# Graph attention with a pre-norm: the normalised rows are formed in a transposed copy of x

## The edit

- The host hands over a second input, xT, x transposed per batch into four chunks of 128 features on the partitions.
- The row statistics of a pair of batches (mean and 1/deviation, two numbers a row) are stored to DRAM and loaded back, spread over all 128 partitions. GpSimd subtracts the mean from xT and multiplies by 1/deviation, both in place. ScalarE and VectorE make the high and the low part from that tile in SBUF, no longer from bank c.
- VectorE's row normalisation and TensorE's transposes stay for batches 0 and 1 alone. Statistics are taken eight batches ahead instead of five; the high and low parts are still made five ahead.
- x, xT and adj are loaded for two batches in one DMA. The weights are loaded from ScalarE's queue.
- The sum with x is written in place into the ring of x tiles, and stored from there; `y` is gone. The store of a batch is issued behind the block moves, not ahead of them.

```diff
-LEAD = 5
+LEAD = 8
+AHEAD = 5
...
+    row_stats = nc.dram_tensor("row_stats", (2, 2, P, 2), F32).ap()
...
+        spread = sb("spread", [P, 2, 2, P, 2])
+        xTs = sb("xTs", [P, BODY, KC, N])
...
         @block.sync
...
+            def store_row_stats(b):
+
+                sp.wait_ge(rstd_done, b.count(1, 2))
+                sp.dma_start(row_stats[b.pair_parity].rearrange("s n k -> n s k"),
+                             moments[:, b.pair, :]).then_inc(row_stats_out[b.pair_parity], 16)
+
+            def load_spread(b):
+
+                sp.wait_ge(row_stats_out[b.pair_parity], b.of_group.count(4, 16 * b.pair_parity))
+                sp.dma_start(spread[:, b.pair_parity, :, :, :].rearrange("p s n k -> p (s n k)"),
+                             row_stats[b.pair_parity].rearrange("s n k -> (s n k)").partition_broadcast(P)
+                             ).then_inc(spread_in[b.pair_parity], 16)
...
             def step(t, halves):
-                u = t - 3
-                b = t + (BODY + 2)
...
+                odd = t.parity == 1
+                q = t + (LEAD - 1)
+                if odd and q.within(B):
+                    store_row_stats(q)
                 if t.within(B):
 
                     sp.wait_ge(blocks_turned, t.count(2, 2))
...
+                if (t - 3).within(B):
+                    store(t - 3, halves)
+                b = t + (LEAD + 2)
+                if not odd and b.within(B):
+                    if (t - 6).within(B):
+
+                        sp.wait_ge(out_done[(t - 6).place], (t - 6).of_group.count(4, 16))
+                        sp.wait_ge(out_done[(t - 5).place], (t - 5).of_group.count(4, 16))
+                    else:
+
+                        sp.wait_ge(stats_done, (b - 3).count(1, 1))
+                    load_x(b, halves)
+                if odd and q.within(B):
+
+                    if (t + 4).within(B) and not t.within(B):
+                        sp.wait_ge(hT_low, (t + 4).count(1, 1))
+                    load_xT(q)
...
+                    load_adj(b)
+                if odd and q.within(B):
+                    load_spread(q)
...
         @block.tensor
...
-                b = t + LEAD
-                if b.within(B):
...
-                    for k in range(KC):
-                        last = pe.transpose(bank_t[:, k, :], hn[:, b.parity, P * k:P * k + P], ident[:])
-                    last.then_inc(hT_ready, 1)
...
+            transposed_rows(Batch(0, 0))
+            transposed_rows(Batch(0, 1))
+            steps(pe, step, drain, first=-3)
...
         @block.scalar
...
             def high_hT(b):
 
-                act.wait_ge(hT_ready, b.count(1, 1))
+                act.wait_ge(xT_normed, b.count(1, -1))
                 tok = slice(b.parity * N, b.parity * N + N)
-                nc.scalar.activation(h_hi[b.pair_parity][:, :, tok], bank_t, ACT.Relu).then_inc(hT_high, 1)
+                nc.scalar.activation(h_hi[b.pair_parity][:, :, tok], xTs[:, b.place, :, :], ACT.Relu).then_inc(hT_high, 1)
...
+            load_weight(0, wqT)
+            load_weight(1, wkT)
+            load_weight(2, wvT)
+            load_weight(3, woT)
...
         @block.vector
...
             def residual(u, halves):
 
                 dve.wait_ge(rows_ready, u.count(1, 1))
-                if (u - 2).within(B):
-                    dve.wait_ge(out_done[u.parity], (u - 2 - u.parity).count(8, 16))
-                nc.vector.tensor_tensor(y[:, u.parity, :], bank_a[:], x_ring(u, halves), ALU.add).then_inc(y_done, 1)
+                nc.vector.tensor_tensor(x_ring(u, halves), bank_a[:], x_ring(u, halves), ALU.add).then_inc(y_done, 1)
...
-                if b.within(B):
-                    norm_rows(b, halves)
+                if t.within(B):
+                    live_rows_only(t, 1)
...
-                if b.within(B):
-                    low_hT(b)
+                b = t + AHEAD
+                if (t + 3).within(B) and b.within(B):
+                    low_hT(b, xTs[:, b.place, :, :])
...
         @block.gpsimd
...
+            def normalise_xT(b):
+
+                mean = spread[:, b.pair_parity, b.parity:b.parity + 1, :, 0].to_broadcast([P, KC, N])
+                rstd = spread[:, b.pair_parity, b.parity:b.parity + 1, :, 1].to_broadcast([P, KC, N])
+
+                pool.wait_ge(xT_in[b.pair_parity], b.of_group.count(4, 16 * b.pair_parity))
+
+                pool.wait_ge(spread_in[b.pair_parity], b.of_group.count(4, 16 * b.pair_parity))
+                nc.gpsimd.tensor_tensor(xTs[:, b.place, :, :], xTs[:, b.place, :, :], mean,
+                                        ALU.subtract).then_inc(centred, 1)
+
+                pool.wait_ge(centred, b.count(1, -1))
+                nc.gpsimd.tensor_tensor(xTs[:, b.place, :, :], xTs[:, b.place, :, :], rstd,
+                                        ALU.mult).then_inc(xT_normed, 1)
+
             def step(t, _):
-                b = t + LEAD
-                if b.within(B):
...
+                b = t + AHEAD
+                if (t + 3).within(B) and b.within(B):
+                    normalise_xT(b)
                 b = t + 1
                 if b.within(B):
                     normalise(b, (0, 1))
...
+    inputs = dict(inputs, xT=x.reshape(x.shape[0], x.shape[1], -1, P).transpose(0, 3, 2, 1))
```

More of the change, by code:

```diff
@@ L62, in of_group, with pair, preln_graph_attention @@
     @property
+    def pair(self):
+        return slice(self.place, self.place + 2)
+    @property
     def of_group(self):
         return self - self.place
-def preln_graph_attention(nc, x, adj, wqT, wkT, wvT, woT, out):
+def preln_graph_attention(nc, x, xT, adj, wqT, wkT, wvT, woT, out):
     B, N, D = x.shape
@@ L80, in preln_graph_attention @@
     MOVED = 16 * len(MOVES)
-    FIRST, LAST = 2, B // BODY - 2
+    FIRST, LAST = 2, B // BODY - 3
     ctx = ExitStack()
@@ L89, in sem @@
         return ctx.enter_context(nc.semaphore(name))
-    x_of = x.rearrange("(g s) n d -> g s n d", s=BODY)
-    adj_of = adj.rearrange("(g s) n m -> g s n m", s=BODY)
+    x_of = x.rearrange("(g s) n d -> g n s d", s=BODY)
+    xT_of = xT.rearrange("(g s) p c n -> g p s (c n)", s=BODY)
+    adj_of = adj.rearrange("(g s) n m -> g n s m", s=BODY)
+    row_stats = nc.dram_tensor("row_stats", (2, 2, P, 2), F32).ap()
     out_of = out.rearrange("(g s) n d -> g s n d", s=BODY)
@@ L104, in preln_graph_attention @@
         stats = sb("stats", [P, 2, 6])
-        moments = sb("moments", [P, 2, 2])
-        rstd = sb("rstd", [P, 2, 2])
-        hn = sb("hn", [P, 2, D])
+        moments = sb("moments", [P, BODY, 2])
+        varsum = sb("varsum", [P, 2, 1])
+        spread = sb("spread", [P, 2, 2, P, 2])
+        xTs = sb("xTs", [P, BODY, KC, N])
         h_hi = [sb(f"h_hi{i}", [P, KC, PAIR], F32R) for i in range(2)]
@@ L126, in preln_graph_attention @@
         o_lo = sb("o_lo", [P, KC, N], F32R)
-        y = sb("y", [P, 2, D])
         ident = sb("ident", [P, P])
         consts = sb("consts", [P, 3])
+        hn = [blocks[1][:, i, :, :].rearrange("p h q -> p (h q)") for i in range(2)]
         stage = [pr[:].rearrange("p h n -> p (h n)"), a[:].rearrange("p h n -> p (h n)"),
@@ L148, in preln_graph_attention @@
         w_low = sem("w_low")
-        x_in = [sem(f"x_in{i}") for i in range(BODY)]
-        adj_in = [sem(f"adj_in{i}") for i in range(BODY)]
-        out_done = [sem(f"out_done{i}") for i in range(2)]
+        x_in = [sem(f"x_in{i}") for i in range(2)]
+        xT_in = [sem(f"xT_in{i}") for i in range(2)]
+        adj_in = [sem(f"adj_in{i}") for i in range(2)]
+        row_stats_out = [sem(f"row_stats_out{i}") for i in range(2)]
+        spread_in = [sem(f"spread_in{i}") for i in range(2)]
+        out_done = [sem(f"out_done{i}") for i in range(BODY)]
         ident_set = sem("ident_set")
@@ L188, in preln_graph_attention @@
         rstd_done = sem("rstd_done")
+        centred = sem("centred")
+        xT_normed = sem("xT_normed")
         normed = sem("normed")
@@ L214, in _ @@
         def _(sp):
-            def load_weight(i, src):
-                sp.dma_start(stage[i].rearrange("p (c n) -> p c n", c=KC),
-                             src.rearrange("(c p) n -> p c n", p=P)).then_inc(w_in[i], 16)
             def load_x(b, halves=range(RING)):
-                sp.dma_start(x_ring(b, halves), x_of[b.group, b.place]).then_inc(x_in[b.place], 16)
-            def load_adj(b):
-                sp.dma_start(adjs[:, b.place, :], adj_of[b.group, b.place]).then_inc(adj_in[b.place], 16)
@@ L225, in store, with load_xT @@
-            def store(u):
+                sp.dma_start(xs[:, halves[b.ahead % RING], b.pair, :],
+                             x_of[b.group, :, b.pair, :]).then_inc(x_in[b.pair_parity], 16)
+            def load_xT(b):
+                sp.dma_start(xTs[:, b.pair, :, :].rearrange("p s c n -> p s (c n)"),
+                             xT_of[b.group, :, b.pair, :]).then_inc(xT_in[b.pair_parity], 16)
+            def load_adj(b):
```

(118 more changed lines are left out.)

## The program it belongs to

```python
h = jnp.maximum(_layernorm(x, axis=-1), 0.0)      # x: (128, 128, 512), float32
# per batch; Wq, Wk, Wv, Wo: 512 x 512; 16 heads of 32; scale = 512 ** -0.5
q, k, v = split_heads(h @ Wq.T), split_heads(h @ Wk.T), split_heads(h @ Wv.T)
a = jnp.einsum('bhnd,bhmd->bhnm', q, k) * scale + (adj + adj)[:, None]
row_nonzero = jnp.any(a != 0, axis=-1, keepdims=True)
a = jnp.where(row_nonzero, a, -jnp.inf)
p = jax.nn.softmax(a, axis=-1)
p = jnp.where(jnp.isnan(p), 0.0, p)
o = jnp.einsum('bhnm,bhmd->bhnd', p, v).transpose(0, 2, 1, 3).reshape(B, N, D)
out = x + o @ Wo.T
```

## Baseline

| | |
|---|---|
| time, median of 3 runs | 1850.43 us (1850.41 to 1850.94) |
| profiled execution: its own time / its span | 1848.3 us / 1846.5 us |
| granted TensorE clock, mean | 0.993 |
| busy, share of the span: PE / weight load / DVE / ACT / POOL | 98% / 87% / 84% / 70% / 30% |
| chain that ended last: PE / DVE / everything else | 95% / 2% / 3% |
| share of the 16 DMA engines taken by the queue | 41.6% |
| moved by DMA | 211.44 MB, 115 GB/s |
| an x load of 256 KB, issue to landing, median | 2.7 us |

### Its profile

How to read it: one execution, slowest core, us unless ns; L and a number is a source line. 1 busy time by engine, 2 the same in 40 slices (tenths; PEclk the granted TensorE clock), 3 DMA queues, 4 the chain that set the end, 5 groups by cost and what they waited for, 6 DMA issues and landing times.

```text
span 1846.5 us, 56452 instructions
## 1 busy us (share of the span) xinstructions
PE 1812.8 (98%) x17968; PEld 1601.2 (87%) x17968; DVE 1556.5 (84%) x5892; ACT 1301.4 (70%) x5259; POOL 553.7 (30%) x777
## 2 busy tenths in 40 slices
PE   6999999999999999999999999999999999999996
PEld 6888888888888888888888888888888888888885
DVE  4898888888888888888888888888888888888864
ACT  3777777767767776776776777677677677767764
POOL 1333323332332332333233233323323323332321
PEclk9999999999999999999999999999999999999998
DMA  4244444444444444444444444444444444444430
GB/s 145 73 128 118 118 122 116 116 122 114 116 117 119 115 116 120 116 116 122 114 116 115 120 116 116 121 115 115 119 117 117 115 121 115 116 122 114 115 102 29
DMA packets 153450, 211.44 MB, mean 115 GB/s; under 512 B 38208, under 2 KB 54592, under 8 KB 153408
## 3 DMA queue, kind: packets, MB, share of 16 engines
q1 hardware_dynamic: 153408, 210.92, 41.6%
HBM read 46.14 MB, written 33.55 MB: 43 GB/s over the span
## 4 chain that ended last, share of the span: by engine, by line
PE 95%; DVE 2%; ACT 1%; DMA 1%; POOL 1%; issue 0%; SPq 0%; DVEq 0%; ACTq 0%
PE bank_a L292 13%; PE bank_a L290 13%; PE bank_a L291 13%; PE bank_c L290 8%; PE quad L305 7%; PE bank_o L339 7%; PE bank_b L290 6%; PE bank_b L292 6%; PE bank_b L291 6%; PE bank_c L292 6%; PE bank_c L291 6%; PE bank_c L390 3%; DMA blocks<-in_L_gnn_Wv 1%; DVE a L659 1%; ACT pr L477 0%; DVE blocks L643 0%
## 5 line engine op out<-in xcount | busy, mean ns | idle before, releaser
L477 ACT ACTIVATE pr<-a,negmax 128x128 f32<-128x128 f32 x2048 | 795.2, 392 | 7.3 <-DVE negmax L659 7.2
L788 POOL TENSOR_TENSOR pr<-pr,inv_live 128x512 f32<-128x512 f32 x384 | 394.1, 1040 | 849.1 <-DVE inv_live L630 849.1
L659 DVE CUSTOM_DVE_ANT_0 a<-quad,adj 128x128 f32<-128x128 f32 x2048 | 448.9, 279 | 2.1 <-PE quad L305 2.1
L477 ACT ACTIVATION_READ_ACCUMULATOR pr<-a,negmax 128x1 f32 x2048 | 389.9, 190 | 0.0
L643 DVE STREAM_TRANSPOSE blocks<-pr 128x1024 f32<-128x1024 f32 x250 | 309.9, 1239 | 55.5 <-POOL pr L788 51.2
L668 DVE TENSOR_REDUCE absmax<-a 128x8 f32<-128x1024 f32 x256 | 310.7, 1214 | 0.0
L498 ACT COPY vs<-bank_c 128x512 f32<-128x512 f32 x128 | 75.1, 587 | 273.8 <-PE bank_c L292 273.7
L503 ACT CAST o_hi<-bank_o 128x512 fp32r<-128x512 f32 x128 | 74.9, 585 | 211.0 <-PE bank_o L339 211.0
L290 PE MATMUL bank_c<-w_hi_v,h_hi 128*128 128x512 f32 x512 | 215.0, 420 | 2.5 <-DVE h_lo L600 2.5
L593 DVE TENSOR_SCALAR hn<-xs,moments,rstd 128x512 f32 (+1 forms) x128 | 123.8, 967 | 107.4 <-PE quad L305 92.3
L290 PE MATMUL bank_a<-w_hi_o,o_hi 128*128 128x512 f32 x512 | 203.9, 398 | 4.7 <-DVE o_lo L607 4.6
(11 more groups left out here) (68 smaller groups left out, 4438.4 us busy)
## 6 DMA issues: line engine op xcount, KB each, us to landing
prT<-blocks SPq DMA_DIRECT2D x2000, 64.0 KB, 2.0
xs<-in_x SPq DMA_DIRECT2D x128, 256.0 KB, 2.7
out<-y SPq DMA_DIRECT2D x128, 256.0 KB, 2.1
adjs<-in_adj SPq DMA_DIRECT2D x128, 64.0 KB, 1.8
pr<-in_L_gnn_Wq SPq DMA_DIRECT2D x1, 1024.0 KB, 6.2
a<-in_L_gnn_Wk SPq DMA_DIRECT2D x1, 1024.0 KB, 8.3
blocks<-in_L_gnn_Wv SPq DMA_DIRECT2D x1, 1024.0 KB, 10.6
prT<-in_L_gnn_Wo SPq DMA_DIRECT2D x1, 1024.0 KB, 9.4
```

The lines of the kernel that those rows point to most:

```text
L477: last = nc.scalar.activation(pr[:, i, :], a[:, i, :], ACT.Exp, bias=negmax[:, b.parity, i:i + 1], scale=-1.0, accum_out=sums[:, b.parity, ...
L659: last = nc.vector.tensor_tensor_reduce(out=a[:, i, :], in0=quad[r][:, c, :], in1=adj2[:, b.parity, :], scale=-SCALE, scalar=3.0e38, op0=A ...
L788: nc.gpsimd.tensor_tensor(pr[:, heads, :], pr[:, heads, :], inv_live[:, b.parity, heads].unsqueeze(2).to_broadcast([P, KC, N]), ALU.mult). ...
```

## Expected

The prediction took TensorE, busy 1400.00 of 1400 us in the steady stretch, to bound the kernel. From 1850.4 us it took 45 for the transposes and added 2 for the start: 1807 us, range 1798 to 1824 us.

## Measured

The kernel now needs 2.9% less time.

The changed kernel takes 1795.84 us, median of 4 runs (1794.25 to 1798.16), against 1850.42 us before: a ratio of 0.9714, 95% interval [0.9698, 0.9729], or 54.6 us less.

The account below looks back on a forecast made before the run.

Parts of the forecast that it names:

- TensorE sets the time: Steady stretch: TensorE is busy 1400.00 of 1400 us, 14.0 us per batch, against VectorE 12.0, ScalarE 10.0, GpSimd 4.3.
- The price of the transposes: TensorE's queue between two q/k products: 0.36 of 0.48 us goes per batch, 45 us over some 124 batches.
- What is added lies beside TensorE: GpSimd's two operations (about 1.04 us each), DMA issues and statistics through DRAM (two transfers, 2 to 3 us) fit beside TensorE.
- also stood in front of the biased maxima: On VectorE: the row normalisation, 0.97 us, goes and had preceded the biased maxima; no term in the sum.
- The start was to lose 2 us: At the start, batch 2 waits for statistics among the weight loads: 3 us better to 8 worse, entered as +2.
- The way to the other side: Statistics or GpSimd's two operations come late once per pair, holding products 1 us per batch: 1929 us; slower given 8%.

## Review

### Why the prediction had the direction right and the gain too small

**The main cause.** Of the 54.6 us, 47.2 were gained in 120 steady steps, which went from 14.01 to 13.61 us. Two things had to go together for that. TensorE's queue lost four transposes per batch, 0.39 us of a step; and the loop of VectorE and GpSimd, which had next to no room behind TensorE's, lost the row normalisation (1 us on VectorE, behind a wait for GpSimd). Four kernels make the table:

| | row normalisation on VectorE | without it |
|---|---|---|
| transposes on TensorE | 1850.4 us (before), step 14.01 | 1843.1 us (the changed kernel with four transposes put back), step 13.99 |
| no transposes | 1826.8 us (parts read in PSUM), step 13.86 | 1795.8 us (the change), step 13.61 |

Taking out the transposes alone gives 24 us; everything of the change but the transposes gives 7, and 5 of these at the start; both together give 55. The table is not a clean square: the kernels on the right read the parts in SBUF and have the change's other edits too. Where both kernels read the parts in SBUF and have no transposes and the old loads, the one with the normalisation took 1894.3 us (step 14.41), 44 us slower than before, and the one without it 1793.4 us (step 13.61).

**TensorE sets the time.** This was right for the kernel before and after. But it was argued from busy shares, VectorE busy 12.0 of 14.0 us, and a share says nothing of the length of a loop. Timeline of the kernel before, GpSimd's 1/deviation and VectorE's normalisation behind it:

```profile
914.84 0.55 POOL L801 TENSOR_TENSOR rstd<-rstd,consts 128x1 f32<-128x1 f32 x1
...
915.69 0.98 DVE L593 TENSOR_SCALAR hn<-xs,moments,rstd 128x512 f32 x1 [0.84 <-PE quad L305]
```

1/deviation was ready at 914.84 + 0.55 = 915.39 us and the normalisation began 0.30 us later, held by TensorE's scores; with the transposes out it begins 0.20 us behind 1/deviation, held by GpSimd. That point had 0.1 us of room, not 2.

**The price of the transposes, 0.36 us each batch, 45 us in all.** The right term, slightly small. The 120 steady steps gave 0.393 us each, 47.2 us; with transposes put back into the changed kernel they cost 45.6 us in these steps, and the whole kernel 47.3 us. The price was read from one gap between two starts, 0.48 us less the usual 0.12; the first product behind the transposes also held its successor for 0.20 us (907.67 to 907.87) instead of 0.12. That makes 0.44 us at this place; where the other 0.05 us is regained in the step was not found.

**What is added lies beside TensorE.** Right. GpSimd's idle time took the two operations, though they cost 1.32 us each and not 1.04, and its older pair grew from 2.04 to 2.58 us. The statistics' two transfers took 4.6 and 4.3 us (medians from issue to landing), not 2 to 3, and are on no steady step's path. The kernel with neither transposes nor normalisation, with no statistics through DRAM and no new work for GpSimd, took 1793.4 us, only 2.4 us less than the change, with the same step. The trip through DRAM, the second input and the added DMA together cost no more than about that. The loads' new queue is worth nothing: with the weights back on the SP queue the time was 1795.1 us.

**The normalisation "also stood in front of the biased maxima".** The prediction saw it and gave it no price, nor a reason for none. In the steady steps it is worth next to nothing by itself, since TensorE then holds the step: 14.01 us before, 13.99 with the transposes put back into the changed kernel. With the transposes gone it decides whether their 0.39 us arrive: the step stayed at 13.86 us with it and came to 13.61 without it. So the forecast of the steady steps came out nearly right by luck in this one point: the same edit took the normalisation away.

**The start was to lose 2 us.** This is the step that failed, and with the small price it put the time below the range. The forecast was 3 us better to 8 us worse, since the first batches would wait for the statistics among the weight loads. The start, until the fifth batch's scores, gained 5.1 us (88.06 to 82.97). Of the 11.6 us between the 1807 us forecast and the 1795.8 us measured, this is 7.1; the price of the transposes is 2.2 and the end 1.8 (the other 0.5 lies between the profiled executions and the medians).

The feared delay was there: the first q product began at 15.99 us instead of 12.75, and ScalarE waited 5.51 us for GpSimd's first normalised xT. But from there to the fifth scores the kernel before needed 75.3 us and the changed one 67.0. Timeline of TensorE and windows of the kernel before, its two longest waits and the two stretches at a granted clock of 0.50 (last column but two):

```profile
20.90 1.12 PE L390 MATMUL bank_c<-ident,hn 128*128 128x128 f32 x4 [3.43 <-DVE hn L593]
...
49.80 0.50 PE L290 MATMUL bank_c<-w_hi_v,h_hi 128*128 128x512 f32 x1 [1.83 <-DVE h_lo L600]
```

```profile
19.82:26.65 6.83, 5.75 (x27) 5.75 (x28) 2.63 (x5) 0.60 (x1) 1.55 (x4) 0.50 0.31 80
50.54:53.95 3.41, 3.41 (x9) 2.67 (x9) 2.50 (x6) 2.52 (x11) 1.51 (x3) 0.50 0.00 0
```

The same of the changed kernel, which has one such stretch:

```profile
35.45 1.17 PE L332 MATMUL quad<-qk 32*128 32x128 f32 x32 [3.20 <-ACT qk L508]
```

```profile
37.12:40.54 3.42, 3.42 (x10) 2.65 (x9) 3.28 (x6) 0.08 (x1) 0.12 (x1) 0.50 0.00 0
```

In that part of the start TensorE waited 7.9 us before and 4.9 after, and its granted clock was 0.50 for 10.2 us before and for 3.4 after. The first wait before is for VectorE's normalised rows, the second for the low part, since bank c serves both transposes and values. Kernels without transposes show what either is worth: freeing the bank brought the fifth scores from 88.55 to 84.17 us; taking out the normalisation brought them from 88.55 to 80.69. With the transposes put back into the changed kernel they began at 82.89, no later than without; but there TensorE waited only 3.1 us in this part and the granted clock did not fall, so this does not show that the transposes cost nothing in the start. That VectorE's relief and the free bank make the start's gain is thus likely from these runs; how they, the transposes and the clock share it in the changed kernel stays open.

**The end, 1.8 us, is the clock.** Both kernels do the same work there. Windows by stretch, the last matmuls of the kernel before and of the changed one:

```profile
1838.00:1846.00 8.00, 4.98 (x12) 3.63 (x12) 0.93 (x2) 0.00 (x0) 0.00 (x0) 0.71 0.09 33
```

```profile
1786.00:1792.00 6.00, 3.03 (x12) 2.17 (x12) 0.77 (x2) 0.00 (x0) 0.00 (x0) 0.96 0.12 44
```

The same twelve matmuls took 4.98 us at a granted clock of 0.71 (the mean of the window) and 3.03 at 0.96, after the same 1.4 us of waiting. Single runs of one kernel differ by 3 to 8 us, so this share is not the change's.

**The way to the other side.** That GpSimd's work or the statistics come late did not happen: over the whole kernel GpSimd's xT operations waited 1.1 us in all for the spread statistics. The real danger was a loop that TensorE's queue had hidden, and it was cleared by the same edit.

### What to carry to other kernels

An engine at 98% hides the loops just behind it. Before pricing an operation taken off it, follow the next loop, engine by engine and wait by wait, and ask what its period is without the first engine: here that loop kept the step at 13.86 us instead of the hoped for 13.61, and at 14.41 where a new source for one VectorE operation lengthened a GpSimd operation too. Then look whether the same edit shortens that loop: here the two halves of the edit gave 24 and 7 us one at a time and 55 together.

### What the runs showed of the hardware

A VectorE operation with two SBUF operands lengthens GpSimd's. With the low part's source in PSUM, GpSimd's pair of 128x512 products took 2.04 us; with the source in SBUF, and VectorE's 0.68 us operation falling into the pair, 2.59 us. VectorE's operation kept its 0.68 us. The Trainium skill, page "SBUF — State Buffer", section "Who interferes with whom", states that a VectorE instruction with two SBUF inputs contends with a GpSimd instruction that reads SBUF, and that the port pair they share is an exclusive lock. The traces agree that they contend. They do not show a block for the whole of the other's operation: VectorE's operation and the second of GpSimd's pair start together, and GpSimd loses 0.55 us, not 0.68.

VectorE's row normalisation took 0.55 us at 6.39 us in the kernel before, with no GpSimd operation beside it, and 0.98 us at 915.69, beside a GpSimd product of 915.35 to 916.39. So nearly half of the 0.97 us that it is priced at may be GpSimd's doing; no run separates this.

With the transposes alone out, the loop of VectorE and GpSimd holds the kernel, and its steps are longer inside the hardware loop than in the unrolled steps around it: 13.65 us unrolled against 13.73 to 14.07 inside with the parts read in PSUM, 14.17 against 14.33 to 14.61 with them read in SBUF. Where TensorE holds the kernel there is no such difference, 13.61 to 13.62 us in both. The cause was not tried.

With the transposes alone out and the parts read in PSUM, TensorE is shown 98% busy, as in the kernel before, while it has 9% of the chain: the busy share alone would not have told that another loop held it.
